# A perceiver's cross attention on one core: a batch's scores in one run behind an older batch's transposes

## What was changed

In each pass the transposes of batch b come first, then a key projection where there is one, then both halves of the scores of batch b + 2 in one run; VectorE's instructions are put in the matching order. Ahead of the loop the scores of batch 1 come before the value transposes of batch 2.

```diff
@@ TensorE
             sim(0, (0, 1))
             feed_forward(NT - 1)
             keys_values(2)
+            sim(1, (0, 1))
             flip_values(2)
-            sim(1, (0, 1))
             for b in range(B):
-                if b + 2 < B:
-                    sim(b + 2, (0,))
+                flip_probs(b)
                 if b + 3 < B:
                     keys_values(b + 3)
-                flip_probs(b)
                 if b + 2 < B:
-                    sim(b + 2, (1,))
+                    sim(b + 2, (0, 1))
                 if b == B - 2:
                     pe.wait_ge(v_copied, B)
                     project(0)
@@ VectorE
             add_feed_forward(NT - 1)
             scale_keys_values(2)
+            tops(1, (0, 1))
             copy_values(2)
-            tops(1, (0, 1))
             for n in range(2):
                 weights(1, n)
             for b in range(B):
                 if b + 3 < AHEAD:
                     scale_keys_values(b + 3)
-                if b + 2 < B:
-                    tops(b + 2, (0,))
+                copy_probs(b)
                 if AHEAD <= b + 3 < B:
                     scale_keys_values(b + 3)
-                copy_probs(b)
                 if b + 2 < B:
-                    tops(b + 2, (1,))
+                    tops(b + 2, (0, 1))
                     weights(b + 2, 0)
                 if b + 3 < B:
                     copy_values(b + 3)
```

## The computation

```python
xn = layer_norm(x, ln_g, ln_b)
cn = layer_norm(context, cln_g, cln_b)
q = (xn @ Wq).reshape(b, n, HEADS, DIM_HEAD).transpose(0, 2, 1, 3) * scale
kv = cn @ Wkv
k, v = (kv[..., :DIM_HEAD], kv[..., DIM_HEAD:])
sim = jnp.einsum('bhid,bjd->bhij', q, k)
attn = jax.nn.softmax(sim, axis=-1)
out = jnp.einsum('bhij,bjd->bhid', attn, v)
out = out.transpose(0, 2, 1, 3).reshape(b, n, INNER) @ Wo
ff = xn @ Wff1
h, gate = (ff[..., :FF_INNER], ff[..., FF_INNER:])
out = out + jax.nn.silu(gate) * h @ Wff2
```

## The kernel as it stood

| what | value |
|---|---|
| time before, median of 3 (lowest to highest) | 1916.7 us (1915.62 to 1917.58) |
| the profiled execution: its own time, its span | 1916.3 us, 1914.5 us |
| busy share of the span: PE, DVE, ACT, POOL | 94%, 55%, 44%, 29% |
| the stage's loop in the timeline | 513 to 657 us |
| one pass, keys from SBUF: from one weighted sum (L2459) to the next, at 520.55 and 590.57 us, 17 passes apart | 4.12 us |
| one pass with its own key projection (L2412): weighted sums at 630.75 and 635.77 us | 5.02 us |
| from 513 to 560 us: PE, DVE, ACT, POOL busy, granted clock | 43.37, 31.50, 31.85, 24.47 of 47.00 us, 0.96 |
| from 560 to 610 us: the same | 46.05, 32.42, 32.35, 24.27 of 50.00 us, 1.00 |
| one maximum on DVE (L2604, 128 x 514) | 0.69 us |
| one half's two exponentials on ACT (L2534), start to the next half's start where nothing waits | 0.91 us |
| one multiply on POOL (L2361), mean | 1070 ns |
| key scaling on DVE (L2590) at 584.14 us | 0.40 us |

### Profiler output for the unedited kernel

How to read it: one execution, slowest core, us unless ns; L and a number is a source line. 1 busy time by engine, 2 the same in 40 slices (tenths; PEclk the granted TensorE clock), 3 DMA queues, 4 the chain that set the end, 5 groups by cost and what they waited for, 6 DMA issues and landing times.

```text
span 1914.5 us, 42986 instructions
## 1 busy us (share of the span) xinstructions
PE 1792.7 (94%) x16790; PEld 1384.6 (72%) x16790; DVE 1049.4 (55%) x2665; ACT 847.6 (44%) x2411; POOL 555.5 (29%) x596
## 2 busy tenths in 40 slices
PE   8999889999999989899999989999799899998998
PEld 6886569844766756699999967777544577766787
DVE  7787752252366438875555545556755555447411
ACT  6664541232266344334333335555511566635332
POOL 4441133100254203301222113332202465514242
PEclk9999889999999999999999999999999999998899
DMA  4221069570124110051899642111011455300397
GB/s 150 53 62 43 13 243 324 192 237 29 26 49 121 37 56 3 25 202 64 306 330 335 246 135 85 48 50 60 4 56 60 111 155 154 100 1 2 125 347 251
DMA packets 88303, 234.02 MB, mean 122 GB/s; under 512 B 10176, under 2 KB 45664, under 8 KB 81600
## 3 DMA queue, kind: packets, MB, share of 16 engines
q1 hardware_dynamic: 78416, 210.61, 33.0%
q0 software_dynamic: 5664, 15.47, 2.5%
q10 hardware_dynamic: 4048, 5.52, 0.9%
HBM read 216.35 MB, written 12.07 MB: 119 GB/s over the span
## 4 chain that ended last, share of the span: by engine, by line
PE 75%; DVE 11%; DMA 5%; issue 4%; ACT 3%; POOL 1%; SPq 0%; ACTq 0%; POOLq 0%; PEldq 0%; DVEq 0%; PEld 0%
PE PS L1137 15%; PE PS L1606 6%; PE PS L1148 5%; PE PS L3682 3%; PE PS L3502 3%; PE PS L3186 3%; PE PS L3707 3%; PE PS L3194 3%; PE PS L2402 2%; PE PS L2459 2%; PE PS L2761 2%; PE PS L2443 2%; PE PS L3219 2%; DMA l1x_probsT<-in_ctx_dram 2%; PE PS L2473 1%
## 5 line engine op out<-in xcount | busy, mean ns | idle before, releaser
L2361 POOL TENSOR_TENSOR l1x_probs<-l1x_probs,l1x_total 128x512 f32<-128x512 f32 x64 | 68.4, 1070 | 208.7 <-DVE l1x_total L2609 208.6
L1606 PE MATMUL PS<-weights,l0x_ctxT 128*128 128x256 f32 x512 | 121.0, 387 | 0.0
L1137 PE MATMUL PS<-l1f_xT,l1f_slot 128*128 128x128 f32 x1024 | 117.0, 275 | 0.0
L1137 PEld LDWEIGHTS PS<-l1f_xT,l1f_slot 128*128 128x128 f32 x1024 | 115.7, 192 | 0.1
L1606 PEld LDWEIGHTS PS<-weights,l0x_ctxT 128*128 128x128 f32 x512 | 94.6, 191 | 14.8 <-issue 2.1
L3156 POOL TENSOR_TENSOR l2x_probs<-l2x_probs,l2x_total 128x512 f32<-128x512 f32 x64 | 65.0, 1038 | 129.7 <-DVE l2x_total L3352 129.7
L95 PE MATMUL PS<-consts 128*128 128x256 f32 x320 | 81.8, 401 | 1.2
L1264 DVE SCALAR_TENSOR_TENSOR l1f_product<-PS,l1f_slot,l1f_side 128x128 f32<-128x128 f32 x128 | 36.0, 344 | 65.9 <-ACT l1f_side L1220 65.9
L3682 PE MATMUL PS<-l3x_keysT,l3x_QW 128*128 128x289 f32 x256 | 69.4, 415 | 1.7 <-issue 1.7
L95 PEld LDWEIGHTS PS<-consts 128*128 128x128 f32 x320 | 61.7, 201 | 12.3 <-issue 4.4
L1090 POOL DMA_INDIRECT l1f_out_dram<-l1f_out,l1f_sort_target_row x23 | 22.7, 986 | 159.5 <-DVE l1f_out L1247 159.5
(11 more groups left out here) (661 smaller groups left out, 4583.7 us busy)
## 6 DMA issues: line engine op xcount, KB each, us to landing
l1f_slot<-in_experts_up_dram SPq DMA_DIRECT2D x16, 2056.0 KB, 9.9
weights<-in_experts_up_dram SPq DMA_DIRECT2D x8, 2056.0 KB, 10.2
l0f_slot<-in_experts_up_dram SPq DMA_DIRECT2D x15, 1024.0 KB, 7.9
weights<-in_experts_down_dram SPq DMA_DIRECT2D x21, 640.0 KB, 5.3
l1f_slot<-in_experts_down_dram SPq DMA_DIRECT2D x16, 640.0 KB, 4.5
l0x_ctxT<-in_ctxT_dram SPq DMA_DIRECT2D x32, 257.0 KB, 2.6
l2x_ctxT<-in_ctxT_dram SPq DMA_DIRECT2D x32, 257.0 KB, 2.7
l3x_ctxT<-in_ctxT_dram SPq DMA_DIRECT2D x32, 257.0 KB, 2.7
```

Source lines behind the costliest of these rows:

```text
L1137: done = nc.tensor.matmul(PS[:, bank + a, m * P:(m + 1) * P], mat[:, c, m * P:(m + 1) * P], x, start=(c == 0), stop=(c == 1))
L1606: last = nc.tensor.matmul(PS[:, 2 * (b % 2) + k, half * D:(half + 1) * D], ctxT[b % SLOTS][:, c, half * P:(half + 1) * P], kw[:, c, k * D: ...
L2361: nc.gpsimd.tensor_tensor(p, p, bcast(total[b % 2][:, 2 * n:2 * n + 2], 2, KEYS), ALU.mult).then_inc(probs_done, 1)
```

## Timing with the edit

The edit saved 0.85% of the run time.

The kernel takes 1899.6 us (median of 4 runs, 1896.64 to 1901.14) against 1916.16 us before (median of 4, 1913.98 to 1917.58), 16.6 us less. The ratio is 0.9915, with a 95% interval of 0.9894 to 0.9937. The forecast was faster, but 1907.5 us in a range of 1902.5 to 1914.

What follows compares the result with a forecast made beforehand. TensorE was taken to bound the loop, but not alone, with the engines behind it tight. Gains of 3.6 us (18 passes), 2.5 us (10 projection passes) and some 3 us (start) sum to 9 us: 1907.5 us, likely 1902.5 to 1914.

Steps and rivals of the forecast that it cites:

- the ten passes with their own key projection: Loop passes of 5.02 us that project their own keys; TensorE's sum there near 4.75, counted as 2.5 us gained.
- the start: Ahead of the loop: batch 0's transposes go first instead of behind other scores, so they and what follows start some 3 us sooner.
- TensorE's sum is near 4.75: In the 10 passes with their own key projection: TensorE's work predicted near 4.75 us against a 5.02 us pass.
- The first 18 passes: Steady loop passes of 4.12 us: 0.2 us gained in each after allowing 0.15 for a hold, 3.6 us in all.
- the 0.34 that TensorE seemed to offer: First 18 passes: covering VectorE's copy with both score halves closes TensorE's idle gap, 0.34 us less a pass.
- the ring: First 18 passes: VectorE's copy, maximum, four exponentials, reciprocal and key scaling before the next copy add to about 3.8 us.
- TensorE's own need, 3.77: First 18 passes: weighted sum 1.09, value transposes 0.37, probability transposes 1.04 and both score halves 1.27 make 3.77 us.
- The way to slower: Loop: scaling waits for both GpSimd multiplies, pass about 5.0 us, kernel about 1927 us; slower by over 0.2% given 0.13.

## Afterwards

### Why the forecast was on the right side and too small

The main cause of the 16.6 us is the ten passes with their own key projection. They fell from 5.02 to 4.20 us and gave 8.1 us, where 2.5 had been counted: 0.42 a pass because VectorE's copy of the transposed probabilities is now covered, and 0.40 because TensorE changes the shape of its weight tile three times in a pass and not five. The other parts came out near the size forecast: 18 passes without a projection gave 4.1 us for 3.6, the start 3.2 for "some 3", and the end of the loop 0.7, which was not counted. 9 us had been forecast.

- **The term that was mis-sized** is "TensorE's sum is near 4.75" for a pass with a projection; it measured 4.20. The prediction does not list the pieces. As they stood in the kernel before, they add to 4.84 with the transposes at 1.04, and to 4.69 with the transposes at 0.89, as behind a projection: weighted sum 1.09, value transposes 0.37, projection 1.07, two halves of the scores 1.27. But 0.15 to 0.20 us of such a figure belongs to the boundary in front of the piece, where the matmuls before it used another shape of weight tile (128 by 128, 64 by 128, 128 by 64). The new order puts the transposes and the projection, both 128 by 128, behind the value transposes, which are too, and joins the halves; five changes of shape in a pass become three. Transposes, projection and both halves then took 0.87, 0.87 and 1.07. With the projection put between the two halves in the changed kernel, the copy still covered, the pass took 4.60: two changes cost 0.40, and the covered copy by itself had given 0.42. With only the projection moved behind the transposes in the kernel before, the halves apart, the first such pass took 4.55, which agrees, but the other nine 5.07: their scores started as the DMA of their keys landed, 1.9 us after its issue.
- **The first 18 passes** were forecast to gain 0.2 of the 0.34 that TensorE seemed to offer, because a ring of VectorE's copy and maximum, ScalarE's four exponentials, the reciprocal and the key scaling adds to about 3.8 us, and GpSimd would hold the scaling. That was right in cause and size: the pass went from 4.12 to 3.91, and the chain of waits shows the ring. With the scaling alone moved out of the ring, to between the two reciprocals, the pass fell to 3.43 and the kernel to 1887.89 us. What was forecast as TensorE's own need, 3.77, was too high for the reason above; in that kernel TensorE sets the pass, with 3.43.
- **The start** gained what was said, but about a third of it for the reason given; that the size fits is luck. The forecast was that the transposes of batch 0 go as soon as GpSimd is through with that batch, and that all behind them moves up. In the trace, scores, transposes and scores took 1.23, 1.90 and 1.16 us before the first weighted sum in the kernel before, at a granted clock of 0.50, against 0.63, 1.04 and 0.63 at full clock: 2.0 of the 3.2 us. TensorE had idled for 1.71 us up to 508.85, and the clock fell at 510; in the changed kernel no wait there is over 0.78 and the clock never leaves 1.00. With only the order ahead of the loop changed TensorE idled for 1.51 us up to 513.07, the clock was at 0.50 from 514 to 517, and 1.72 of the 3.17 us came, 1.05 of them by the order.
- **The way to slower**, GpSimd holding the scaling for both multiplies of a pass, did not come about: the scaling's median is 542 ns against 428 where it begins ahead of them, and it ends while they still run (572.29, multiplies from 570.98 to 573.19).

What stays open is why a boundary costs 0.15 to 0.20 us: the runs show that it goes with a change of the weight tile's shape, and no run changed the shape alone with the order kept. The waits at semaphores are argued to be no part of it, since the transposes and the projection carry the same waits in both places. That the lower clock comes of the longer wait is likewise argued, from one traced execution of each kernel: it fell ahead of the first weighted sum in all three kernels with the old order in the loop and in none of the three with the new.

### What to carry to other kernels

A duration taken from a chain of waits holds the cost of what stood in front of it; before such figures are added up in a new order, look whether the new neighbour shares the tile shape, and price runs of one shape, not pieces. When a wait of the bounding engine is closed, add up the ring of the other engines as well, with what they share: the smaller of the two gains is the one that comes, and the ring names the next change, here one instruction moved by one place, for 0.48 us a pass.

### What the runs showed of the hardware

- A change of the shape of TensorE's weight tile between two runs of matmuls costs 0.15 to 0.20 us at full clock: the projection of 128 x 257 took 1.07 behind scores on 64 rows and 0.87 behind transposes; two halves of the scores took 1.26 apart and 1.07 together; eight transposes took 1.02 to 1.04 behind scores, 0.89 behind a projection and 0.87 behind other transposes.
- VectorE's product of two SBUF operands is held when GpSimd's multiply is already at work: 542 ns in the median (from 571.75, with multiplies from 570.98), 1251 at worst (from 509.14, with multiplies from 508.08 to 510.11). It took 0.42 us with GpSimd idle (at 498.77 in the kernel before) and 428 ns where it began 0.14 ahead of a multiply. The same product with one operand in PSUM took 426 to 427 ns in all ten passes, though GpSimd was at work at 596.55, when one of them ran (its multiplies ran from 595.07 to 597.10). The Trainium skill, "SBUF — State Buffer", Who interferes with whom, says that a VectorE instruction with two SBUF inputs contends with a GpSimd instruction that reads SBUF, and that one with at most one such input, outside the two-port modes, does not. The traces agree on both.
- An idle spell of TensorE of 1.71 us, up to 508.85, was followed from 510 by more than 6 us at half clock in the middle of a busy kernel. That cost about 2 us ahead of the first weighted sum, more than the 1.05 that the reordering there gave by itself.
